# Moving an out-degree histogram, and half of its one-hot rows, from one edge pass to the next in a chained graph-network kernel

**Trace summary.** One profiled execution on the slowest core, in us unless ns is written; L12 is line 12 of the kernel. 1 busy time (PEld: TensorE's weight loads), 2 busy tenths in 40 slices (PEclk: granted clock), 3 DMA queues, 4 the chain that ended last, 5 costly groups with the idle time before them and its releaser, 6 DMA issues. The chain is left out here.

```text
span 5535.4 us, 76120 instructions
## 1 busy us (share of the span) xinstructions
PE 4541.3 (82%) x21191; PEld 3380.0 (61%) x21191; DVE 4291.6 (78%) x12728; ACT 2965.4 (54%) x7552; POOL 3169.8 (57%) x2813
## 2 busy tenths in 40 slices
PE   4999999999588888578886788888857647878887
PEld 3888888888456666456664455555534436665555
DVE  5999999999688888499994577777768868875554
ACT  2999999999434444244443455555535533431111
POOL 3666666665376675243331777777354525547777
PEclk9999999999789999788888899999978879999998
DMA  4898888888534443267775355555447765544444
GB/s 144 300 314 311 309 309 310 310 310 307 191 115 126 126 131 115 82 235 265 259 265 164 111 162 151 151 150 150 135 151 255 253 211 162 173 153 137 148 150 130
DMA packets 645564, 1096.75 MB, mean 198 GB/s; under 512 B 82230, under 2 KB 465654, under 8 KB 645021
## 3 DMA queue, kind: packets, MB, share of 16 engines
q1 hardware_dynamic: 525978, 837.91, 44.3%
q0 software_dynamic: 119168, 253.97, 15.9%
HBM read 523.88 MB, written 575.95 MB: 199 GB/s over the span
## 5 line engine op out<-in xcount | busy, mean ns | idle before, releaser
L1384 POOL DMA_INDIRECT got<-F,index x392 | 506.7, 1293 | 504.2 <-PE acc L1534 398.4
L838 PE MATMUL mm<-w,tt 128*128 128x264 f32 x3136 | 733.6, 387 | 2.6 <-ACT tt L882 2.6
L838 PEld LDWEIGHTS mm<-w,tt 128*128 128x128 f32 x3136 | 583.1, 191 | 93.3 <-ACT tt L882 2.8
L1543 ACT ACTIVATE rows<-acc 128x260 f32<-128x260 f32 (+1 forms) x588 | 227.5, 387 | 564.3 <-PE acc L1534 564.3
L1530 PE MATMUL acc<-got,sel 128*128 128x260 f32 (+1 forms) x1176 | 426.3, 450 | 98.8 <-DVE sel L1505 92.9
L804 POOL DMA_INDIRECT place<-PLACE,place_ix x392 | 415.8, 1061 | 119.5 <-issue 119.5
L2625 DVE SCALAR_TENSOR_TENSOR agg<-mask,agg,acc 128x128 f32<-128x128 f32 x784 | 248.6, 344 | 249.8 <-PE acc L2612 142.5
L838 PE MATMUL mm<-wl,tt 128*128 128x264 f32 x1568 | 413.7, 387 | 1.3 <-ACT tt L882 1.3
L776 POOL DMA_INDIRECT xd<-in_x_dram,index x196 | 226.1, 1153 | 316.0 <-DMA XD<-xd 284.7
L1274 PE MATMUL kv<-wkv,ht 128*128 128x512 f32 x784 | 386.1, 616 | 0.1
L1534 PE MATMUL acc<-rows,carry 128*128 128x260 f32 (+1 forms) x1008 | 349.7, 431 | 8.4 <-ACT rows L1543 2.0
(11 more groups left out here) (390 smaller groups left out, 13413.1 us busy)
## 6 DMA issues: line engine op xcount, KB each, us to landing
F<-f1o SPq DMA_DIRECT2D x97, 528.0 KB
F<-f2o SPq DMA_DIRECT2D x97, 528.0 KB
HL<-ho SPq DMA_DIRECT2D x97, 528.0 KB
xin<-in_x_dram SPq DMA_DIRECT2D x97, 512.0 KB, 5.6
H<-h SPq DMA_DIRECT2D x97, 512.0 KB, 3.3
X<-x3o SPq DMA_DIRECT2D x97, 512.0 KB, 3.4
out_dram<-oo SPq DMA_DIRECT2D x97, 512.0 KB
drow<-DSTF SPq DMA_DIRECT2D x84, 448.0 KB
```

What stands on the lines that cost most here:

```text
L838: last = nc.tensor.matmul(mm[PAIR[stage, q]][:, r, 0:F2W], lhs[:, q, 2 * r + k, :], w[:, k, :], start=(k == 0), stop=(k == KB - 1))
L1384: nc.gpsimd.indirect_dma_start(out=buf[:, n % SLOTS, t, :], out_offset=None, in_=table, in_offset=bass.IndirectOffsetOnAxis(ap=index[:, n ...
L1543: nc.scalar.activation(self.rows[:, n % 2, t, :], self.acc[tile % 2][:, 0:self.width], ACT.Copy)\
```

**Old kernel.**

- median of 3 runs: 5528.15 us (5484.44 to 5533.44)
- the profiled execution: its time, its span: 5537.19 us, 5535.4 us
- TensorE (PE), VectorE (DVE) busy, of the span: 82%, 78%
- ScalarE (ACT), GpSimd (POOL) busy, of the span: 54%, 57%
- first edge pass: histogram products, first and last start: 1503.1 us, 2232.6 us
- one low and one high one-hot tile on DVE, mean: 354 ns, 438 ns
- ScalarE copy of 128x512 out of PSUM (L882), mean: 590 ns
- ScalarE relu with a bias column, 128x512 (L2875), mean: 688 ns

**Reference program.**

```python
def _L3_gnn_ref(h5_all, edge_index, edge_weight, W6, b6, W7, b7, Wp, bp):
    ...
    src, dst = (edge_index[0], edge_index[1])
    deg_out = jax.ops.segment_sum(edge_weight, src, num_segments=N_NODES)
    deg_in = jax.ops.segment_sum(edge_weight, dst, num_segments=N_NODES)
    norm = edge_weight * jax.lax.rsqrt(deg_out[src] * deg_in[dst] + EPS)
    h6 = _gcn_layer(h5_all, W6, b6, src, dst, norm, N_NODES)
    ...
# The first layer is two attention layers (GAT); each is one "edge pass" here:
def _gat_layer(x, src, dst, W, a_src, a_dst, b, n, h, c):
    feat = (x @ W).reshape(n, h, c)
    ...
    m = jax.ops.segment_max(e, dst, num_segments=n)
    ee = jnp.exp(e - m[dst])
    s = jax.ops.segment_sum(ee, dst, num_segments=n)
    alpha = ee / (s[dst] + 1e-16)
    out = jax.ops.segment_sum(alpha[:, :, None] * feat[src], dst, num_segments=n)
```

**Patch.** The histogram moves from the first GAT edge pass to the second. VectorE still makes the 128-wide low one-hot; the 392-wide high one-hot is now made by ScalarE in two operations, `Square(iota - hi)` and then `Relu(1 - square)`. The products and the copy and store of DEG move too. In the second pass the histogram's tiles lie in the room of buffers used only before its first group, and its PSUM bank is made free by putting `back` into the unused end of `turned` (in both passes).

```diff
+                    link(V.tensor_scalar(hi_f[:, :], hi_f[:, :], -1.0, None, ALU.mult))
...
-                self.back = self.ps("back", [P, GS + 1, H])
+                free = slice(SE, SE + (GS + 1) * H)
+                self.back = self.turned[:, free].rearrange("p (t h) -> p t h", h=H)
...
# first edge pass, VectorE
-                            V.tensor_scalar(hot_lo[:, tile % HOTS, :], iota_f[:, 0:P], lo_f[:, tile:tile + 1],
-                                            ew[:, tile:tile + 1], ALU.is_equal, ALU.mult)
-                            V.tensor_scalar(hot_hi[:, tile % HOTS, :], iota_f[:, :], hi_f[:, tile:tile + 1], None, ALU.is_equal)\
-                                .then_inc(d["hot"], 1)
...
-                            source_hots(a, range(3))
                             ph.segment_most(dve, link, a)
...
-                            source_hots(a, range(3, GS))
                             ph.differences(dve, a)
...
# first edge pass, TensorE
-                            tile = n * GS + t - (GS - HOTS)
-                            if t < GS and 0 <= tile < T:
-                                hold(pe, d["hot"], tile + 1, None)
-                                nc.tensor.matmul(ps_deg[:, :], hot_lo[:, tile % HOTS, :], hot_hi[:, tile % HOTS, :],
-                                                 start=(tile == 0), stop=(tile == T - 1)).then_inc(d["hot_used"], 1)
...
# second edge pass, GpSimd
+                        if n == 1:
+                            pool.wait_ge(d["top"], 1)
+                            nc.gpsimd.iota(iota_i, [[1, NCOL]], base=0, channel_multiplier=0).then_inc(d["iota"], 1)
...
# second edge pass, VectorE
+                    def low_hots(n, tiles):
+                        for t in tiles:
+                            tile = n * GS + t
+                            hold(dve, d["hot_used"], tile - HOTS + 1, None)
+                            V.tensor_scalar(hot_lo[:, tile % HOTS, :], iota_f[:, 0:P], lo_f[:, tile:tile + 1],
+                                            ew[:, tile:tile + 1], ALU.is_equal, ALU.mult).then_inc(d["lo"], 1)
...
                             ph.select(dve, b).then_inc(d["msg"], 1)
+                        if within(b):
+                            low_hots(b, range(3))
                         if within(a):
                             ph.segment_most(dve, link, a)
...
                             link(ph.gat_output(dve, link, x, row, den[:, :, :], fe[:, :, :]))
+                        if within(b):
+                            low_hots(b, range(3, GS))
                         if within(a):
                             ph.differences(dve, a)
...
+                        if n == NS + 1:
+                            dve.wait_ge(d["hot_used"], T)
+                            V.tensor_copy(deg_out, ps_deg[:, :]).then_inc(d["out_sums"], 1)
...
# second edge pass, TensorE
                         for t in range(GS + 2):
                             if within(b) and t < GS:
                                 ph.accumulate(pe, b, t)
+                            tile = (n - 1) * GS + t - (GS - HOTS)
+                            if t < GS and 0 <= tile < T:
+                                hold(pe, d["lo"], tile + 1, None)
+                                hold(pe, d["hi"], tile + 1, None)
+                                nc.tensor.matmul(ps_deg[:, :], hot_lo[:, tile % HOTS, :], hot_hi[:, tile % HOTS, :],
+                                                 start=(tile == 0), stop=(tile == T - 1)).then_inc(d["hot_used"], 1)
                             if within(a) and t == 4:
                                 ph.turn_back(pe, a)
...
# second edge pass, ScalarE
+                    def high_hot(tile):
+
+                        if tile == 0:
+                            act.wait_ge(d["iota"], 2)
+                        hold(act, d["hot_used"], tile - HOTS + 1, None)
+                        hot = hot_hi[:, tile % HOTS, :]
+                        nc.scalar.activation(hot, iota_f, ACT.Square, bias=hi_f[:, tile:tile + 1]).then_inc(d["apart"], 1)
+                        act.wait_ge(d["apart"], tile + 1)
+                        nc.scalar.activation(hot, hot, ACT.Relu, bias=1.0, scale=-1.0).then_inc(d["hi"], 1)
...
                             if within(b) and t < GS:
                                 ph.take_rows(act, b, t)
+                                high_hot(b * GS + t)
```

More of the change, by code:

```diff
@@ L1324, in __enter__ @@
                 self.pen_in = self.slots("pen_in", 2)
+                assert SE + (GS + 1) * H <= 1024
                 self.done = {k: self.sem(k) for k in ("start", "warm", "ch", "top", "turned", "most", "back", "diff", "wt",
@@ L1589, in gnn_program @@
         with SoftPass(HQ, 2, D + HQ, (F1, 0), (F1, 1), F2) as ph:
-            ph.step("iota", "hot", "hot_used", "out_sums", "own", "x", "neg", "exp", "g", "tp", "gt", "mm", "ew_turned", "sums", "sums_turned", "tile_sums",
+            ph.step("own", "x", "neg", "exp", "g", "tp", "gt", "mm", "ew_turned", "sums", "sums_turned", "tile_sums",
                     "carry_turned", "ends", "ends_turned", "tile_ends", "end_turned", "filled", "filled_turned")
@@ L1599, in gnn_program @@
             mm = ph.ps("mm", [P, 512])
-            ps_deg = ph.ps("ps_deg", [P, NCOL])
             spare = o[:, 0, :, :].rearrange("p t w -> p (t w)")
[L1602 to L1606, removed]
+            assert 1024 + 2 * T <= GS * D
             TB = T // 2
@@ L1698, in _ @@
                 def _(pool):
-                    nc.gpsimd.iota(iota_i[:, :], [[1, NCOL]], base=0, channel_multiplier=0).then_inc(d["iota"], 1)
                     ph.start_pool(pool)
@@ L1724, in _ @@
                     every(4, group)
-                    sp.wait_ge(d["out_sums"], 1)
-                    sp.dma_start(DEG.rearrange("(p c) a -> p (c a)", p=P), deg_out[:, :]).then_inc(deg_stored, 16)
                     ph.end_stores(sp)
-                    sp.wait_ge(deg_stored, 16)
                 @block.vector
@@ L1783, in group @@
                         if within(a):
-                            source_hots(a, range(3, GS))
                             ph.differences(dve, a)
-                        if n == NS:
-                            dve.wait_ge(d["hot_used"], T)
-                            V.tensor_copy(deg_out[:, :], ps_deg[:, :]).then_inc(d["out_sums"], 1)
                     every(3, group)
@@ L1866, in gnn_program @@
             ph.step("x1", "stats", "tp", "gt", "qm", "q", "chunks_turned", "chunk_sums", "sums_turned", "chunk_carry",
-                    "carry_turned", "filled", "filled_turned")
+                    "carry_turned", "filled", "filled_turned", "iota", "lo", "apart", "hi", "hot_used", "out_sums")
             d = ph.done
@@ L1880, in gnn_program @@
             LC = 2 * HQ
-            keep, kept, fill = (ph.sb(k, [CP, CJ * P]) for k in ("keep", "kept", "fill"))
+            room = ph.sb("room", [P, 3 * CJ * P])
+            keep, kept, fill = (room[0:CP, k * CJ * P:(k + 1) * CJ * P] for k in range(3))
+            hot_lo = room[:, 0:HOTS * P].rearrange("p (k w) -> p k w", k=HOTS)
+            hot_hi = room[:, HOTS * P:HOTS * (P + NCOL)].rearrange("p (k w) -> p k w", k=HOTS)
+            iota_at = HOTS * (P + NCOL)
+            assert iota_at + 3 * NCOL <= 3 * CJ * P
+            iota_i, iota_f, deg_out = (room[:, iota_at + k * NCOL:iota_at + (k + 1) * NCOL] for k in range(3))
+            iota_i = iota_i.bitcast(I32)
+            ps_deg, deg_stored = ph.ps("ps_deg", [P, NCOL]), ph.sem("deg_stored")
             sums, sums_row = ph.sb("sums", [CP, 2]), ph.sb("sums_row", [1, 2, CP])
@@ L1975, in _ @@
                     every(5, group)
+                    sp.wait_ge(d["out_sums"], 1)
+                    sp.dma_start(DEG.rearrange("(p c) a -> p (c a)", p=P), deg_out[:, :]).then_inc(deg_stored, 16)
                     ph.end_stores(sp, x1_out, q_out)
+                    sp.wait_ge(deg_stored, 16)
                 @block.vector
@@ L1983, in _ @@
                     fill_scores(dve, link)
+                    def low_hots(n, tiles):
[4 more added lines that the diff above has]
+                                            ew[:, tile:tile + 1], ALU.is_equal, ALU.mult).then_inc(d["lo"], 1)
                     def group(n):
                         a, b, x = n, n - 1, n - 2
+                        if n == 1:
+                            dve.wait_ge(d["iota"], 1)
+                            V.tensor_copy(iota_f, iota_i).then_inc(d["iota"], 1)
+                            dve.wait_ge(d["iota"], 2)
                         if within(a):
```

**After the run.** The kernel needs nearly the same time, 0.43% more.

The change makes the kernel slightly slower: 5557.52 us against 5532.09 us (medians), a ratio of 1.0043 with a 95% interval of 1.0033 to 1.0053. The profiled executions span 5552.6 and 5535.4 us, 17 us apart; of these, 13 us have come up by the last group of the second edge pass and 4 us behind it.

The account below looks back on a forecast made before the run. GpSimd's gathers were taken to bound the first pass, a loop through TensorE's tile loop, the last `qo` and `wt` the second. 5528 - 92 + 146 = 5582 us, 8 times in 10 within 5515 to 5630 us.

Parts of the forecast that it names:

- The sign: Whole kernel: forecast slower, 5582 us; chances 0.48 slower by over 1%, 0.42 within 1%, 0.10 faster by over 1%.
- both limits: First pass: GpSimd's 14 gathers and gaps, 22.3 us a group; second pass: the loop through `wt`, though VectorE looks like the limit.
- the loop: Second pass: messages, TensorE's whole tile loop, last `qo`, `wt`, `crow`, messages again; seven products lie wholly in it, 5.7 us.
- First pass, forecast 92 us: First pass: a group falls from 25.8 to 22.5 us, 3.3 less; 28 groups give back about 92 us.
- Second pass, forecast 146 us: Second pass: seven products of 0.82 us lengthen the loop, taken as 5.2 us a group, 28 times, about 146 us.
- small gaps: Second pass, TensorE: some of the products' 5.7 us a group lands in small gaps, so 5.2 us is taken.
- VectorE's low one-hots hide: Second pass: VectorE's 7 low one-hots, 2.5 us, hide in its new wait.
- The strongest case for the other side: VectorE alone holds the second pass, which pays 70 us; 5506 us, or 5480 if the first gives more; no separate chance.
- ScalarE's two operations hide: Second pass: two operations of about 0.6 us make ScalarE's tile step some 2.5 us, just below TensorE's 2.8 us.

**Why the prediction was wrong.**

It forecast 5582 us (+54 us), slower, from a first pass that gives back 92 us and a second that takes 146 us. The kernel got slower, by 24 us, inside the stated range. The sign, both limits and the loop were right. What failed is the size of the second pass's term: seven added TensorE products were put at 5.2 us a group, and they cost 3.74 us from the fifth group on (146 us forecast for the pass, 96 us measured).

**The main cause of the measured outcome.** The histogram's seven TensorE products per group stand in a loop that sets the time of the second pass: VectorE's messages, TensorE's tile loop, ScalarE's last copy out of PSUM (`qo`), the exponentials `wt` that ScalarE makes behind it, and `crow`, VectorE's first operation for the next messages. The products lengthen each group from 23.07 to 26.81 us, 96 us in all, and that is more than the 82 us that the first pass gives back. Adding only such products to the second pass of the kernel before gave the same 26.81 us. Moving `wt` ahead of the last `qo` in the changed kernel took the group to 23.90 us and the whole kernel to 5491.26 us, ratio 0.992 to the kernel before; part of that is the clock, since a group takes 25.34 us at clock 1.00 with `wt` in its old place. In the traces the loop shows as VectorE's wait for `wt`: from 2440 to 2840 us 11.7 us in 13 of 17 groups before, 32.5 us in all 15 groups after.

The 0.992 isn't the worth of moving the histogram alone. The kernel before has `wt` in the late place too, and no run moved it there. Its groups in which `crow` doesn't wait take 22.24 us, 0.83 us less than the mean, so by that estimate the move would save it some 23 us (28 times 0.83), of the 41 us between 5532.09 and 5491.26 us.

**First pass, forecast 92 us: nearly right.** The argument was that GpSimd's 14 gathers and their gaps, 22.3 us, are a floor below which the group can't go, though TensorE and VectorE lose some 5 us of work each. The group went from 26.31 to 23.19 us (forecast 22.5), and VectorE now waits 3.8 us a group for gathered rows. The saving is a little smaller than 28 times 3.1 us because the first groups gained only half as much: from the first to the fifth `crow` the kernel before takes 96.4 us, the changed one 90.3. That the gathers bind is read from the waits of the two traces; no run changed the gathers.

**Second pass, forecast 146 us: the step that failed.** It took 5.2 us a group, from seven products of 0.82 us (5.7 us) less a bit for small gaps. Measured: 3.74 us from the fifth group on, and 2.4 us in the four steps before that (from the first to the fifth `crow`, 82.4 us before and 92.0 us after). Two things were off.

- A product costs 0.66 us, not 0.82. The row of 0.82 us is the span of two overlapping matmul records, from the first start to the modelled end. What a product adds to a loop is the spacing of starts. ScalarE copies the sum of each tile out of PSUM (`rows`), and in the timeline the copies of two successive tiles start 1.96 us apart before and 2.62 us apart after. The rows of the kernel before:

```profile
2611.23 0.39 ACT L1543 ACTIVATE rows<-acc 128x260 f32<-128x260 f32 x1 [0.49 <-PE acc L1534]
...
2613.19 0.39 ACT L1543 ACTIVATE rows<-acc 128x260 f32<-128x260 f32 x1 [0.49 <-PE acc L1534]
```

  and of the changed kernel:

```profile
2602.64 0.39 ACT L1546 ACTIVATE rows<-acc 128x260 f32<-128x260 f32 x1 [0.49 <-PE acc L1537]
...
2605.26 0.39 ACT L1546 ACTIVATE rows<-acc 128x260 f32<-128x260 f32 x1 [0.49 <-PE acc L1537]
```

  Seven times 0.66 is 4.6 us. The Trainium skill ("Perfetto Trace Analysis", Tensor Engine Instruction) says that the end of a TensorE instruction in a profile is estimated, not observed; these spans, which reach into the next instruction's, agree. This error alone is 1.1 us a group, 31 us of the 50 us by which the pass was missed.

- The clock gave some of it back. TensorE waits 3.5 us for the messages in each group, and behind that wait it mostly runs for a while at the lower of its two clock levels, 1.2 instead of 2.4 GHz (a pair of 392-column records spans 1.06 us at 2618.54 us and 0.82 us later). Such a stretch of the changed kernel, then one of its groups with such a stretch and one without:

```profile
core 0: us, PE busy (x) PEld busy (x) DVE busy (x) ACT busy (x) POOL busy (x), PEclk, DMA share, GB/s
2615.60:2618.50 2.90, 2.90 (x7) 1.93 (x6) 2.87 (x2) 1.43 (x3) 0.00 (x0) 0.50 1.06 362
...
2583.86:2610.89 27.03, 22.65 (x104) 16.80 (x102) 23.53 (x51) 18.26 (x44) 7.84 (x7) 0.94 0.66 222
2504.47:2529.81 25.34, 20.96 (x104) 15.84 (x102) 23.38 (x52) 18.26 (x44) 8.02 (x8) 1.00 0.66 227
```

  The kernel before has groups of two kinds too, both with a lower clock:

```profile
2554.82:2577.06 22.24, 17.26 (x83) 13.29 (x81) 21.48 (x44) 11.01 (x30) 8.67 (x8) 0.92 0.74 252
2691.70:2715.37 23.67, 19.77 (x95) 15.24 (x92) 21.47 (x45) 11.13 (x30) 8.68 (x8) 0.86 0.79 266
```

  With the products added, the mean clock over 2440 to 2840 us rose from 0.88 to 0.95. TensorE's busy time rose by 3.7 us a group (324.32 / 400 x 23.07 = 18.7 to 334.24 / 400 x 26.81 = 22.4), 0.9 us less than the products' 4.6. The prediction had no term for this. The small gaps that it counted on are not where the 0.9 us went: TensorE stands idle 4.4 us of a group in both kernels (23.07 - 18.7 and 26.81 - 22.4), so by this estimate the difference is the clock. What the clock costs was shown apart: filling the wait with products whose result is thrown away brought the clock to 1.00 and every group to 25.34 us, against 27.03 us in 20 of the 23 groups from the fifth on and 25.34 us in the other three. The Trainium skill ("TensorE: Matmul & The Clock Gate", HAM oscillation) describes such a loop, in which every wait brings the slower clock back; this trace agrees for 20 of these 23 groups and not for the three. What spared them is open: TensorE waited 3.47 us ahead of the spared group above as well, which began its products at 2508.11 us.

**VectorE's low one-hots hide: right.** With the products alone, and no one-hot made in the pass, the group was as long as with them, 26.81 us. VectorE is the next limit, at about 24 us a group: 24.21 us with the products cut to 4 columns (VectorE busy 96%), 23.90 us with `wt` moved (97%). The strongest case for the other side (VectorE alone holds the pass, 5506 us, or 5480 us if the first pass gives more) therefore described a kernel one wait away from this one.

**ScalarE's two operations hide: right.** They take 0.61 and 0.53 us a tile, and leaving them out changed the group from 26.81 to 26.74 us and the time by nothing that can be measured (5555.52 us). The Trainium skill ("ScalarE: Activation LUTs", What ACT_TABLE_LOAD costs) has 280 ns plus 0.833 ns an element with a bias column and 186 ns plus 0.833 ns with immediates, an estimate of 607 and 513 ns for 392 columns. The trace agrees within 1% and 3% (medians of 612 and 530 ns).

**What to carry to other kernels.**

Before moving work to a pass where an engine "has room", look for the loop that the pass runs in: an engine with 19% idle time can still have all of its work on that loop, when its idle time is a wait for the loop's next turn. Then look at the order of instructions on the engine that closes the loop: here one small `wt`, placed behind the last copy of a group, decided whether the group took 26.81 us, set by a loop with seven more products in it, or 23.90 us, set by VectorE. Size an added TensorE product by the spacing of starts and not by its row (here 0.66 us and not 0.82), and look at the granted clock on both sides (here 0.88 and 0.95).

**What the runs showed of the hardware that was not expected.**

- Work that is thrown away made the kernel faster: five products of 392 columns in TensorE's 3.5 us wait raised the granted clock from 0.95 to 1.00 and took 38 us off (5557.52 to 5519.83 us).
- The clock also reached 1.00 where the wait only got shorter: with `wt` moved the matmuls waited at most 2.3 us for the messages, and the stretches at the lower level were gone.
- The same wait didn't always bring the lower clock: ahead of the products at 2508.11 us TensorE waited 3.47 us, and the group kept clock 1.00 and took 25.34 us. Three of 23 groups did so, the others took 27.03 us at 0.94. The cause is open.
- A VectorE one-hot with two operand columns hardly gets cheaper with its width: 284 ns at 4 columns, 344 ns at 128. Narrowing such an operation is no way to take it out of an experiment.
